# First batch's last sums, turned output and last norm in other PSUM banks, its tail ahead of the second batch's Mamba steps

## The chip, the cores and the metric

The kernel runs on one core of a Trainium2 chip. The metric is the device time of one execution, in microseconds (us). A core has five engines that run their own instruction streams and wait for each other only by semaphores: TensorE (PE in the rows; PEld is its weight load), VectorE (DVE), ScalarE (ACT), GpSimd (POOL) and SyncE (SP, which here only issues DMAs).

## The reference

Two batches (b = 0, 1) of 128 tokens with 256 features go through one block. Cut to what matters:

```python
x = x + xattn(layernorm(x), ctx_2048, mask)        # softmax over 2048 keys, readout
x = x + mamba(layernorm(x), ...)
x = x + moe(layernorm(x), ...)

# mamba: 512 channels, 16 states per channel, 128 steps in time
hidden, gate = split(x @ in_proj_w)
u = silu(conv4(hidden) + conv_b)
dt, B, C = split(u @ x_proj_w); B, C, dt = rms(B), rms(C), rms(dt)
dt = softplus(dt @ dt_proj_w + dt_proj_b)
s = exp(dt * A) * s + dt * u * B;  y = sum_n(s * C)    # scan over time
out = ((y + u * D) * silu(gate)) @ out_proj_w
# moe: softmax router, top 6 of 16 experts, plus one shared expert,
# each silu(x @ w_gate) * (x @ w_up) @ w_down
```

## The kernel before, in words

Each engine has one instruction stream, written out by hand as a long list of calls of small helpers. What an engine does next is set by that list alone, and a step starts when its semaphore waits are met. So an instruction that waits holds back all that stands behind it on its engine.

**Names.** A helper's first argument is the batch, or a running number m of 0 to 15 for the scan steps: m = 8b + 2i + half, with i one of four groups of 128 channels and half one of two groups of eight states. Step m consists of:

- `decays` (ACT, L649, eight ACTIVATEs): exp(dt·A) into the tile dA,
- `inputs(m)` (DVE, L1032): dt·u·B into the PSUM banks 0 and 1 (named work in the rows),
- `recur(m)` (DVE, L1044): the scan itself, into the tile st,
- `times_c(m)` (POOL, L474): times C. For m = 7 and 15 it is `times_c_last` on DVE (L1056, two halves),
- `sum_states(m)` (PE, L1544): eight transposes that add the states up in a PSUM bank.

dA and st have four buffers each: `decays` of step m waits for `recur(m-4)`, and `recur(m)` for `sum_states(m-4)`.

**Batch's preparation.** Before its scans, a batch needs `in_proj`, `conv`, `gate_proj`, `x_proj` on PE; `conv_tanh`, `gate_tanh`, `squares` on ACT; `silu_h` (L966), `gate_sum` (L935) on DVE; two rms factors on POOL (`rsqrt_rms`, L440 and L442); `normed_dt` (L972), `normed_bc` (L977) and, through PE, `dtT_copy` (L983) and `bcT_copy` (L987, after which SP spreads the rows of B and C over all partitions through DRAM); `dt_bias`, `dt_proj` on PE (L1510, L1516); then the softplus: `softplus_exp` on ACT (L620, L622), `softplus_w`, `_rounding`, `_base` on DVE (L992, L996, L1001), `softplus_ln` on ACT (L627), and dt and dt·u (for batch 1 on POOL, L458 and L462). Ln is in another activation table than Exp and Tanh, so an ACT_TABLE_LOAD stands before Ln and another before the next Exp.

**Batch's tail.** After its scans: `gated` (DVE, L1065) in two parts (three channel groups, then the last), `turn_y` (PE, L1558), `yT_copy` (ACT, L697), `out_proj` (PE, L1566), `residual2` and `norm2` (DVE, L1071 to L863), `variance2` (ACT, L615), `xT(2, b)` (PE, L1377), `xT_copy` (ACT, L553), and `router`.

**Experts.** 18 experts or halves of the shared one, in nine pairs per batch: `gate_up` (PE, L1601; in batch 1 L1596 in three passes of a split format), `ffn_tanh` (ACT, L668, and L675 for the up half in batch 0), `twice_silu` (DVE, L1112), `product` (POOL, L494; batch 1 on DVE, L1145), `turn_h` (PE, L1614), `hT_copy` (ACT, L706), `down` (PE, L1627). `route` (DVE, L1080 to L1104) makes the experts' weights from `gate_exp` (ACT, L657). `gate_up` number k goes to one of three banks and waits for `twice_silu(k-3)`.

**What the banks did to the order.** PSUM has eight banks: work 0 to 5, tr_ps, acc_ps. Bank 4 is also called xt_ps and bank 5 tok_ps. Before the change the last channel group's sums of batch 0 (`y_ps(0, 3)`), its turned output, `xT(2, 0)` and the router's logits all lie in bank 4, which batch 1's `x_proj` result (`xp_ps`) also holds until `normed_dt(1)` and `normed_bc(1)` have read it. So `skip_D(0, 3)`, the first write of batch 0's last sums, waits for both (L1527, L1528), and the preparation of batch 1 is listed ahead of the last scan of batch 0. Batch 0's experts then run on PE, ACT and POOL beside batch 1's eight scan steps.

The lists touched by the change are those of POOL (from L497), ACT (from L712), DVE (from L1218) and PE (from L1631).

## Time and profile before

| what | us |
|---|---|
| median of three runs | 173.6 (171.46 to 175.29) |
| the profiled execution's own time | 173.29 |
| its span, first to last instruction | 171.5 |
| time around the span | 1.79 |

The profile is of one execution. A row of its timeline has the start, the length, the engine, the line, the operation with output and inputs, shapes, how many instructions were merged, and in square brackets how long the engine had been idle before it and who released it. A PE fp32 matmul leaves two records, so a count of 8 is four matmuls.

### The profile page before, as it was taken

What the parts mean: (1) busy time and instruction counts of PE and PEld (TensorE: products, weight loads), DVE (VectorE), ACT (ScalarE), POOL (GpSimd) and SP (SyncE); (2) the same over time, 40 slices, a digit from 0 to 9 for tenths busy, and PEclk for the clock granted to TensorE, in tenths of its full rate; (3) what the DMA queues carried; (4) which work ended last, traced back from release to release, by engine and by line L of the source; (5) the groups of instructions that cost most, each with busy time, mean ns of one, the idle gap of its engine ahead of it and who ended that gap; (6) DMA issues with size and microseconds to landing.
All of it is one profiled execution on the core that took longest, in us unless ns stands there. A gap on an engine that the chain in (4) does not pass through costs nothing. (4 is left out here: it accounts for less than half of the span.)

```text
span 171.5 us, 2628 instructions
## 1 busy us (share of the span) xinstructions
PE 157.0 (92%) x816; PEld 121.4 (71%) x816; DVE 122.4 (71%) x234; ACT 104.1 (61%) x286; POOL 80.7 (47%) x67
## 2 busy tenths in 40 slices
PE   6999998999798959996669899999999999999993
PEld 6536765743687838975446577778868999989982
DVE  4437854457988999699628989999975679863520
ACT  2032501139999962547967989996387587782430
POOL 3300214080014756757341389997757945753200
PEclk9999999999969996999999999999999999999999
DMA  4999999501999999920077000000000000000000
GB/s 147 384 359 365 393 392 348 178 0 67 308 398 383 377 385 378 381 92 4 4 211 278 0 4 0 6 0 0 0 4 0 0 0 31 6 0 0 0 6 31
DMA packets 14928, 25.37 MB, mean 148 GB/s; under 512 B 1217, under 2 KB 10177, under 8 KB 14914
## 3 DMA queue, kind: packets, MB, share of 16 engines
q1 hardware_dynamic: 14914, 25.20, 41.7%
q8 instruction: 7, 0.11, 0.3%
q14 instruction: 7, 0.06, 0.1%
HBM read 24.90 MB, written 0.29 MB: 147 GB/s over the span
## 5 line engine op out<-in xcount | busy, mean ns | idle before, releaser
L649 ACT ACTIVATE dA<-dt_sb,negA_sb 128x127 f32<-128x127 f32 x128 | 38.8, 399 | 0.4 <-POOL dt_sb L458 0.4
L1044 DVE TENSOR_TENSOR_SCAN st<-dA,work 128x1024 f32<-128x1024 f32 x16 | 36.5, 2280 | 1.6 <-ACT dA L649 1.1
L474 POOL TENSOR_TENSOR st<-st,bc 128x1024 f32<-128x1024 f32 x7 | 16.5, 2356 | 20.1 <-DVE work L1032 17.6
L1627 PE MATMUL acc_ps<-big,ffn_buf 128*128 128x256 f32 (+1 forms) x100 | 24.2, 381 | 0.5 <-ACT ffn_buf L706 0.5
L1601 PE MATMUL work<-big,xT_sb 128*128 128x352 f32 x72 | 22.9, 461 | 0.0
L483 POOL TENSOR_TENSOR w_lo<-big,w_hi 128x704 fp32r<-128x704 f32 x9 | 16.6, 1852 | 12.3 <-PE work L1596 6.2
L668 ACT ACTIVATE ffn_buf<-work,half_rate 128x176 f32<-128x176 f32 x36 | 14.6, 410 | 10.3 <-PE work L1596 9.1
L1627 PEld LDWEIGHTS acc_ps<-big,ffn_buf 128*128 128x128 f32 (+1 forms) x100 | 18.1, 190 | 3.1 <-ACT ffn_buf L706 1.0
L474 POOL TENSOR_TENSOR st<-st,probs 128x1024 f32<-128x1024 f32 x7 | 16.5, 2359 | 5.2 <-ACT bc L675 2.7
L1544 PE MATMUL work<-ident,st 128*128 128x128 f32 x128 | 16.6, 275 | 2.2 <-POOL st L474 1.9
L1544 PEld LDWEIGHTS work<-ident,st 128*128 128x128 f32 x128 | 14.4, 141 | 4.4 <-POOL st L474 2.3
L1601 PEld LDWEIGHTS work<-big,xT_sb 128*128 128x128 f32 x72 | 13.1, 190 | 6.0 <-issue 0.4
L1112 DVE SCALAR_TENSOR_TENSOR ffn_buf<-ffn_buf,work 128x176 f32<-128x176 f32 x36 | 11.4, 328 | 7.8 <-ACT ffn_buf L668 6.9
L687 ACT CAST w_hi<-big 128x1408 fp32r<-128x1408 f32 x9 | 12.1, 1371 | 3.7 <-DVE st L1044 3.7
L494 POOL TENSOR_TENSOR bc<-ffn_buf,bc 128x352 f32<-128x352 f32 x9 | 12.3, 1368 | 4.2 <-DVE ffn_buf L1112 4.2
L1401 PE MATMUL work<-big,xT_sb 128*128 128x512 f32 x28 | 13.4, 607 | 0.1
L1596 PE MATMUL work<-w_hi,x_hi 128*128 128x352 f32 x36 | 13.1, 365 | 0.0
L1419 PE MATMUL work<-big,probs 128*128 128x256 f32 x48 | 11.6, 390 | 0.8 <-ACT probs L573 0.8
L1123 DVE TENSOR_TENSOR w_lo<-big,w_hi 128x704 fp32r<-128x704 f32 x9 | 9.2, 1020 | 3.8 <-PE work L1596 3.0
L706 ACT COPY ffn_buf<-tr_ps 128x384 f32<-128x384 f32 (+1 forms) x18 | 8.0, 443 | 6.1 <-PE tr_ps L1614 6.0
L1596 PE MATMUL work<-w_hi,x_lo 128*128 128x352 f32 x36 | 11.6, 323 | 0.0
L1596 PE MATMUL work<-w_lo,x_hi 128*128 128x352 f32 x36 | 11.6, 323 | 0.0
(180 smaller groups left out, 281.4 us busy)
## 6 DMA issues: line engine op xcount, KB each, us to landing
big<-in_w SPq DMA_DIRECT2D x9, 704.0 KB, 10.2
big<-in_ctx_t SPq DMA_DIRECT2D x8, 512.0 KB, 7.7
big<-in_ctx_n SPq DMA_DIRECT2D x4, 1024.0 KB, 12.2
big<-in_w SPq DMA_DIRECT2D x6, 384.0 KB, 11.8
...
```

What stands on the lines that cost most here:

```text
L474: g.tensor_tensor(flat, flat, bc_sb[b][:, lo:lo + NH * T], ALU.mult).then_inc(s["mulC_done"], 1)
L483: g.tensor_tensor(w13_lo[:, p % 2, n13 // 2:n13], w13_flat(p)[:, n13 // 2:n13], w13_hi[:, p % 3, n13 // 2:n13].bitcast(F32), ALU.subtract) ...
L494: g.tensor_tensor(h_ring[:, 0, at:at + 2 * I].rearrange("p (e i) -> p e i", e=2), tg[:, k:k + 2, :], up_w[:, k:k + 2, :], ALU.mult).then_i ...
L649: last = a.activation(dA[:, m % 4, n, 1:T], dt_sb[:, b, i, 1:T], ACT.Exp, scale=negA_sb[:, i, nn:nn + 1])
L668: a.activation(tg[:, k % 4, :], gu_ps(k)[:, 0:I], ACT.Tanh, scale=half_rate[:, b:b + 1])\
L687: a.copy(w13_hi[:, p % 3, :], w13_flat(p)).then_inc(s["hi_ready"], 1)
L1044: v.tensor_tensor_scan(st[:, m % 4].rearrange("p n t -> p (n t)"), dA[:, m % 4].rearrange("p n t -> p (n t)"), in_ps, 0.0, ALU.mult, ALU.a ...
L1401: last = t_.matmul(sc_ps(b, j), xT_sb[:, b, c, :], ctxT_sb(b)[:, j, c, :], start=False, stop=(c == KD - 1))
L1544: last = t_.matmul(y, st[:, m % 4, n, :], ident[:, :], start=False, stop=(half == 1 and n == NH - 1), is_transpose=True)
L1596: last = t_.matmul(gu_ps(k)[:, 0:2 * I], x_part, w_part, start=(c == 0 and w_part is w_hi and x_part is xh), stop=(c == KD - 1 and x_part ...
L1601: last = t_.matmul(gu_ps(k)[:, 0:2 * I], xT_sb[:, b, c, :], w13_sb(p)[:, c, e, :], start=(c == 0), stop=(c == KD - 1))
L1627: last = t_.matmul(acc_ps[:, b * D:(b + 1) * D], hT[0:m, k % 2, q * P:(q + 1) * P], w2_sb(p)[0:m, q, :], start=(c == 0), stop=(c == ENDS[- ...
```

## The change

Four things are put elsewhere: batch 0's last sums and the last part of its turned output go from bank 4 to bank 2, its xT(2, 0) and its router logits from bank 4 to bank 1. Banks 0 and 1 take the scan inputs and bank 2 takes batch 1's dt, so waits change with it:

```diff
         def y_ps(b, lo, hi):
             if lo == CT - 1:
-                return work[:, 0, lo * P:hi * P] if b else xt_ps[:, 0:P]
+                return work[:, 0, lo * P:hi * P] if b else work[:, 2, 0:P]
...
         def yT_ps(b, lo, hi):
             if not b and lo:
-                return xt_ps[:, P:2 * P]
+                return work[:, 2, P:2 * P]
...
         def xT_ps(l, b):
-            return work[:, 1, 0:D] if l == 2 and b else xt_ps[:, 0:D]
+            return work[:, 1, 0:D] if l == 2 else xt_ps[:, 0:D]
 
         def lg_ps(b):
-            return work[:, 2, D:D + E] if b else xt_ps[:, D:D + E]
+            return work[:, 2, D:D + E] if b else work[:, 1, D:D + E]
...
             def normed_dt(b):
                 dve.wait_ge(s["rr_ready"], 2 * b + 1)
+                dve.wait_ge(s["ss_ready"], 3 * (b + 1))
...
                 elif m == 2 * CT:
                     dve.wait_ge(s["dtu1_ready"], 1)
+                if m == 2 * CT:
+                    dve.wait_ge(s["ex_ready"], 1)
...
                 if l == 2 and b == 0:
-                    pe.wait_ge(s["dtn_ready"], B)
-                    pe.wait_ge(s["bcn_ready"], B)
+                    pe.wait_ge(s["scan_done"], 2 * CT)
...
             def dt_bias(b):
-                pe.wait_ge(s["x1_ready"], b + 1)
                 if not b:
+                    pe.wait_ge(s["x1_ready"], 1)
                     pe.wait_ge(s["hpad_dve"], 1)
+                else:
+                    pe.wait_ge(s["yT_ready"], 2)
...
                 if i == CT - 1 and not b:
-                    pe.wait_ge(s["dtn_ready"], B)
-                    pe.wait_ge(s["bcn_ready"], B)
+                    pe.wait_ge(s["x1_ready"], B)
...
                     elif k == 2:
-                        pe.wait_ge(s["ex_ready"], 1)
+                        pe.wait_ge(s["dtn_ready"], B)
+                        pe.wait_ge(s["bcn_ready"], B)
```

The call lists of four engines are written in another order. SP's is the same. Of the lists the diff shows here the lines of the turning point on ACT and two on POOL:

```diff
+            decays(0, 3, 1)
             conv_tanh(1, 0)
+            gate_tanh(1)
             squares(1)
-            gate_tanh(1)
-            decays(0, 3, 1)
-            softplus_exp(1)
-            softplus_ln(1)
-            load_exp()
...
+            times_c(6)
             rsqrt_rms(1, 0)
             rsqrt_rms(1, 1)
-            times_c(6)
```

Line numbers of the changed kernel are three higher from the middle of the file on (L1044 becomes L1047, L1065 becomes L1068). Three places of the order follow.

**VectorE, end of batch 0's scans.** st is the output of a scan, work of `inputs`, u_sb of `silu_h(1, 0)`, sg_sb<-work of `gated`, dtn of `normed_dt(1)`. Before:

```order
L1032 TENSOR_TENSOR work<-bc0,dtu_sb 128x1024
L966 SCALAR_TENSOR_TENSOR u_sb<-th,work 128x512
L1044 SCALAR_TENSOR_TENSOR st<-dA,work 128x1024
L1032 TENSOR_TENSOR work<-bc0,dtu_sb 128x1024
L935 SCALAR_TENSOR_TENSOR sg_sb<-thg,tr_ps 128x512
L972 TENSOR_SCALAR dtn<-work,rr 128x128
L1065 SCALAR_TENSOR_TENSOR sg_sb<-work,sg_sb 128x384
L983 COPY dtT<-tr_ps 128x128
L977 TENSOR_TENSOR bcn<-work,rr 128x32
L1044 SCALAR_TENSOR_TENSOR st<-dA,work 128x1024
L992 TENSOR_SCALAR cg<-thg 128x512
L1056 TENSOR_TENSOR st<-st,bc0 128x512 x2
```

and now:

```order
L1035 TENSOR_TENSOR work<-bc0,dtu_sb 128x1024
L1047 SCALAR_TENSOR_TENSOR st<-dA,work 128x1024
L1035 TENSOR_TENSOR work<-bc0,dtu_sb 128x1024
L966 SCALAR_TENSOR_TENSOR u_sb<-th,work 128x512
L1047 SCALAR_TENSOR_TENSOR st<-dA,work 128x1024
L1059 TENSOR_TENSOR st<-st,bc0 128x512 x2
L1068 SCALAR_TENSOR_TENSOR sg_sb<-work,sg_sb 128x384
L1068 SCALAR_TENSOR_TENSOR sg_sb<-work,sg_sb 128x128
L973 TENSOR_SCALAR dtn<-work,rr 128x128
L978 TENSOR_TENSOR bcn<-work,rr 128x32
L935 SCALAR_TENSOR_TENSOR sg_sb<-thg,tr_ps 128x512
L984 COPY dtT<-tr_ps 128x128
```

`recur(6)` no longer stands behind `silu_h(1, 0)`, and `recur(7)`, its product with C and both parts of `gated` stand ahead of `normed_dt(1)`.

**TensorE, batch 0's last sums to its last norm.** L1544 (now L1547) is `sum_states(6)` and `(7)`, L1487 (L1489) turns dt, L1516 (L1520) is `dt_proj(1)`, L1566 (L1569) `out_proj`, L1377 (L1379) `xT(2, 0)`. Before:

```order
L1487 MATMUL tr_ps<-ident,dtn 128x128
L1516 MATMUL work<-dtT,dtw_sb 128x128 x4
L1558 MATMUL work<-ident,sg_sb 128x128 x3
L1493 MATMUL acc_ps<-ident,bcn 32x128
L1531 MATMUL work<-diag_D,u_sb 128x128
L1544 MATMUL work<-ident,st 128x128 x16
L1558 MATMUL work<-ident,sg_sb 128x128
L1566 MATMUL work<-outw_sb,u_sb 128x256 x4
L1377 MATMUL work<-ident,xn_sb 128x128 x2
```

and now:

```order
L1547 MATMUL work<-ident,st 128x128 x16
L1561 MATMUL work<-ident,sg_sb 128x128 x4
L1569 MATMUL work<-outw_sb,u_sb 128x256 x3
L1489 MATMUL tr_ps<-ident,dtn 128x128
L1569 MATMUL work<-outw_sb,u_sb 128x256
L1514 MATMUL work<-pick,row_parts 128x512
L1520 MATMUL work<-dtT,dtw_sb 128x128 x4
L1495 MATMUL acc_ps<-ident,bcn 32x128
L1379 MATMUL work<-ident,xn_sb 128x128 x2
```

`dt_proj(1)` and the turns before it, which stood ahead of the sums, now stand behind `out_proj` of batch 0.

**ScalarE, from batch 1's softplus to its first decays.** th, thg and the two L627 rows are the softplus, u_sb is `yT_copy(0)` and `(1)`, L649 is `decays(1, 0, 0)`, sc is `gate_exp(0)`. Before:

```order
L620 ACTIVATE th<-work 128x512
L622 ACTIVATE thg<-th 128x512
L627 ACT_TABLE_LOAD
L627 ACTIVATE th<-cg 128x128
L627 ACTIVATE th<-cg 128x384
L634 ACT_TABLE_LOAD
L697 COPY u_sb<-work 128x384
L697 COPY u_sb<-work 128x128
L649 ACTIVATE dA<-dt_sb,negA_sb 128x127 x8
L615 ACTIVATE xn_sb,mv<-xn_sb 128x256
L553 COPY xT_sb<-work 128x256
L657 ACTIVATE sc,exs<-work,nlg,rstd 128x16
```

and now, from the variance on:

```order
L615 ACTIVATE xn_sb,mv<-xn_sb 128x256
L620 ACTIVATE th<-work 128x512
L622 ACTIVATE thg<-th 128x512
L553 COPY xT_sb<-work 128x256
L627 ACT_TABLE_LOAD
L627 ACTIVATE th<-cg 128x128
L627 ACTIVATE th<-cg 128x384
L657 ACT_TABLE_LOAD
L657 ACTIVATE sc,exs<-work,nlg,rstd 128x16
L668 ACTIVATE ffn_buf<-work,half_rate 128x176
L675 ACTIVATE bc0<-work,rate_sq 128x176
L668 ACTIVATE ffn_buf<-work,half_rate 128x176
```

The softplus and both table loads now stand between batch 0's variance and its `gate_exp(0)`, and `decays(1, 0, 0)` follows after two experts' tanhs (the row after one more L675). The explicit load of the Exp table (L634) stays in the list, but now in the middle of batch 0's decays, so batch 1's softplus is followed by a load that the build puts before `gate_exp(0)`.

## Rows read from the trace of the kernel before

**Rows 1.** The page, its part 1: busy time of each engine.

```profile
PE 157.0 (92%) x816; PEld 121.4 (71%) x816; DVE 122.4 (71%) x234; ACT 104.1 (61%) x286; POOL 80.7 (47%) x67
```

**Rows 2.** Windows: stretch, its length, busy us (instructions) of PE, PEld, DVE, ACT, POOL, clock, DMA.

```profile
84.00:92.00 8.00, 6.03 (x26) 4.25 (x27) 2.93 (x18) 5.45 (x18) 3.73 (x6) 1.00 0.66 204
92.00:118.00 26.00, 25.54 (x124) 18.87 (x123) 25.13 (x28) 24.48 (x81) 20.94 (x11) 1.00 0.05 20
133.00:164.10 31.10, 31.06 (x185) 28.91 (x184) 20.04 (x55) 18.67 (x37) 16.26 (x12) 1.00 0.02 5
```

**Rows 3.** Chain that ended last, in order of time: start, us, what.

```profile
122.84 2.29 DVE st L1044
...
128.66 1.74 PE work L1566 x8
```

**Rows 4.** Timeline, DVE at the end of batch 0's scans.

```profile
72.78 0.69 DVE L966 SCALAR_TENSOR_TENSOR u_sb<-th,work 128x512 f32<-128x512 f32 x1 [1.45 <-ACT th L602]
75.69 1.23 DVE L1032 TENSOR_TENSOR work<-bc,dtu_sb 128x1024 f32<-128x1024 f32 x1
78.66 2.29 DVE L1044 TENSOR_TENSOR_SCAN st<-dA,work 128x1024 f32<-128x1024 f32 x1
81.38 1.28 DVE L1056 TENSOR_TENSOR st<-st,bc 128x512 f32<-128x512 f32 x2
```

**Rows 5.** Timeline, PE and DVE from the last sums of batch 0 to its residual.

```profile
82.11 1.26 PE L1544 MATMUL work<-ident,st 128*128 128x128 f32 x8 [0.20 <-DVE st L1056]
84.24 0.33 PE L1558 MATMUL work<-ident,sg_sb 128*128 128x128 f32 x1 [0.87 <-DVE sg_sb L1065]
84.88 1.99 PE L1566 MATMUL work<-outw_sb,u_sb 128*128 128x256 f32 x8 [0.31 <-ACT u_sb L697]
86.91 0.42 DVE L1071 SCALAR_TENSOR_TENSOR x_sb<-work,x_sb 128x256 f32<-128x256 f32 x1 [2.54 <-PE work L1566]
```

**Rows 6.** Timeline, batch 1's dt from its turn on PE to its decays on ACT.

```profile
77.83 0.33 PE L1487 MATMUL tr_ps<-ident,dtn 128*128 128x128 f32 x1 [0.99 <-DVE dtn L972]
78.54 1.16 PE L1516 MATMUL work<-dtT,dtw_sb 128*128 128x128 f32 x8 [0.38 <-DVE dtT L983]
79.74 0.60 ACT L620 ACTIVATE th<-work 128x512 f32<-128x512 f32 x1 [1.11 <-PE work L1516]
81.02 1.28 ACT L627 ACT_TABLE_LOAD   x1
82.31 0.72 ACT L627 ACTIVATE th<-cg 128x128 f32<-128x128 f32 x2
83.05 1.28 ACT L634 ACT_TABLE_LOAD   x1
85.36 2.44 ACT L649 ACTIVATE dA<-dt_sb,negA_sb 128x127 f32<-128x127 f32 x8 [0.37 <-POOL dt_sb L458]
```

**Rows 7.** Timeline, router to the second half of batch 1's first scans.

```profile
90.13 0.36 ACT L657 ACTIVATE sc<-work,nlg,rstd 128x16 f32<-128x16 f32 x1 [1.24 <-DVE nlg L1083]
92.17 1.23 DVE L1032 TENSOR_TENSOR work<-probs,dtu_sb 128x1024 f32<-128x1024 f32 x1
93.56 2.28 DVE L1044 TENSOR_TENSOR_SCAN st<-dA,work 128x1024 f32<-128x1024 f32 x1
97.77 2.28 DVE L1044 TENSOR_TENSOR_SCAN st<-dA,work 128x1024 f32<-128x1024 f32 x1
```

**Rows 8.** Timeline, ACT's two tanh pairs ahead of decays, and a wait of DVE.

```profile
96.10 0.41 ACT L668 ACTIVATE ffn_buf<-work,half_rate 128x176 f32<-128x176 f32 x1
...
97.27 2.44 ACT L649 ACTIVATE dA<-dt_sb,negA_sb 128x127 f32<-128x127 f32 x8
...
100.77 0.34 DVE L1112 SCALAR_TENSOR_TENSOR ffn_buf<-ffn_buf,work 128x176 f32<-128x176 f32 x1 [0.73 <-ACT bc L675]
```

**Rows 9.** Windows of one us around batch 1's in_proj (columns as in rows 2).

```profile
60.00:61.00 1.00, 0.11 (x1) 0.00 (x0) 1.00 (x2) 1.00 (x5) 1.00 (x1) 1.00 1.04 389
65.00:66.00 1.00, 1.00 (x7) 1.00 (x6) 1.00 (x1) 0.00 (x0) 1.00 (x1) 0.50 1.06 379
```

More of the change, by code:

```diff
@@ L531, in _ @@
             product(6)
+            product(7)
             low(0)
@@ L534, in _ @@
             rsqrt_var(2, 1)
-            product(7)
             product(8)
@@ L734, in _ @@
             pT_copy(1, 1)
+            decays(0, 1, 0)
             pT_copy(1, 2)
-            decays(0, 1, 0)
             pT_copy(1, 3)
@@ L1278, in _ @@
             inputs(6)
-            silu_h(1, 0)
             recur(6)
             inputs(7)
+            silu_h(1, 0)
+            recur(7)
+            times_c_last(0)
+            gated(0)
+            gated(1)
+            normed_dt(1)
+            normed_bc(1)
             gate_sum(1)
-            normed_dt(1)
-            gated(0)
             dtT_copy(1)
-            normed_bc(1)
-            recur(7)
+            residual2(0)
+            norm2(0)
+            bcT_copy(1)
             softplus_w(1)
-            times_c_last(0)
             softplus_rounding(1)
             softplus_base(1)
-            gated(1)
-            bcT_copy(1)
-            residual2(0)
-            norm2(0)
             route(0)
@@ L1319, in _ @@
             inputs(13)
+            twice_silu(12)
             recur(13)
-            twice_silu(12)
             twice_silu(13)
+            twice_silu(14)
             inputs(14)
@@ L1325, in _ @@
             inputs(15)
-            twice_silu(14)
             recur(15)
@@ L1329, in _ @@
             times_c_last(1)
+            twice_silu(15)
             gated(3)
@@ L1656, in _ @@
             in_proj(0)
+            gate_proj(0, 0)
+            conv(0)
             mask_bias(1, 1)
-            conv(0)
-            gate_proj(0, 0)
+            gate_proj(0, 1)
             x_proj(0)
-            gate_proj(0, 1)
             scores(1, 1)
@@ L1688, in _ @@
             skip_D(0, 2)
-            gate_proj(1, 1)
-            x_proj(1)
             sum_states(4)
             sum_states(5)
-            turn_dt(1)
-            dt_proj(1)
-            turn_y(0)
-            turn_bc(1)
+            gate_proj(1, 0)
+            x_proj(1)
+            gate_proj(1, 1)
             skip_D(0, 3)
@@ L1699, in _ @@
             sum_states(7)
+            turn_y(0)
             turn_y(1)
             out_proj(0)
+            turn_dt(1)
             out_proj(1)
+            dt_bias(1)
+            dt_proj(1)
+            turn_bc(1)
             xT(2, 0)
-            skip_D(1, 0)
             router(0)
@@ L1711, in _ @@
             turn_h(0, 0)
+            gate_up(0, 2, 1)
             down(0, 0)
-            gate_up(0, 2, 1)
             gate_up(0, 3, 0)
             gate_up(0, 3, 1)
+            gate_up(0, 4, 0)
+            turn_h(0, 1)
             sum_states(8)
-            turn_h(0, 1)
-            gate_up(0, 4, 0)
+            down(0, 1)
             gate_up(0, 4, 1)
-            down(0, 1)
+            turn_h(0, 2)
             gate_up(0, 5, 0)
             sum_states(9)
-            turn_h(0, 2)
+            skip_D(1, 1)
+            turn_h(0, 3)
             gate_up(0, 5, 1)
-            turn_h(0, 3)
             gate_up(0, 6, 0)
-            skip_D(1, 1)
-            down(0, 2)
+            sum_states(10)
             gate_up(0, 6, 1)
             gate_up(0, 7, 0)
-            sum_states(10)
+            down(0, 2)
+            turn_h(0, 4)
+            down(0, 3)
+            gate_up(0, 7, 1)
+            gate_up(0, 8, 0)
+            gate_up(0, 8, 1)
             sum_states(11)
             skip_D(1, 2)
-            turn_h(0, 4)
-            down(0, 3)
+            sum_states(12)
+            sum_states(13)
             turn_h(0, 5)
-            gate_up(0, 7, 1)
-            gate_up(0, 8, 0)
-            sum_states(12)
             down(0, 4)
-            sum_states(13)
-            gate_up(0, 8, 1)
             skip_D(1, 3)
+            turn_y(2)
             sum_states(14)
-            turn_y(2)
             sum_states(15)
```

127 lines of the change are left out of this document (64 added, 63 removed).

## The prediction

> **What bounds the kernel now.** I read the busy shares first, then the windows by stage, the chain that ended last, and the timeline of the stretch that the change rewrites. On the page no engine is full over the whole span except PE in name: 157.0 of 171.5 us, with DVE at 122.4 [rows 1]. By stage it is plainer. From 133 to 164 us PE is busy 31.06 of 31.10 us: batch 1's experts are bound by PE alone [rows 2]. From 92 to 118 us three engines are nearly full at once: PE 25.54, DVE 25.13 and ACT 24.48 of 26 us [rows 2]. From 84 to 92 us none is: DVE works 2.93 of 8 us [rows 2]. The chain says which engine decides: it runs over DVE's scans until 125.13 and over batch 1's tail with its output product at 128.66 [rows 3]; then come PE's matmuls of the third window [rows 2]. So the end is the end of `recur(15)`, 125.13, plus some 46 us of fixed work: 171.5 − 125.1 = 46.4. The order behind `recur(15)` on PE keeps the same items: the turned output, the last `down`s of batch 0, `xT(2, 1)`, then batch 1's experts. The question is therefore one number: when does `recur(15)` end after the change?
>
> **Part 1, batch 0's scans and tail come earlier.** Before, `recur(6)` cannot start until `silu_h` is through (72.78 + 0.69, with some overlap 73.4), and that had waited 1.45 us for a tanh [rows 4]. `recur(7)` starts at 78.66, though `inputs(7)` ended at 76.92: batch 1's small steps stand between [rows 4]. Now `inputs(6)`, which ended 1.45 before `silu_h` at 71.33, is followed by the scan (2.28, to 73.6), `inputs(7)` (1.23, to 74.9), `silu_h` (to 75.5, its tanh now stands behind one more group of decays and ends about 73.6 in place of 72.75, still in time), `recur(7)` to 77.8, the two products with C (1.28) to 79.1. That is 3.5 us earlier than 82.66. The last half sum takes some 0.6 more: 79.7 in place of 83.37 (82.11 + 1.26) [rows 5]. `gated` now follows at once; before it came 0.5 us late behind the softplus. From the start of `turn_y` to that of `out_proj` I keep 0.64 (84.24 to 84.88) [rows 5]: 80.1 to 80.75. `out_proj`'s eight records (1.99 us) are parted by the turn of dt, 0.15: end at 82.9 in place of 86.87. `residual2` starts at 83.0 in place of 86.91, **3.9 us earlier** [rows 5].
>
> PE supports this only just: conv(1) (to 72.2), `sum_states(3)` to `(5)` at about 1 us each, the gate and x projections (2.4 us) bring it to 77.8 before `sum_states(6)`, with 1.3 us in hand before the last product.
>
> **Part 2, batch 1's preparation comes later.** `turn_dt` ran at 77.83 [rows 6]. Now it stands behind three quarters of `out_proj` and runs at 82.3. From it to `dt_proj` 0.71 (77.83 to 78.54), so 83.0; but `out_proj(1)` and `dt_bias` end at 83.2, then `dt_proj` to 84.3. On ACT the variance (0.5, from 84.15) comes first, so the Abs starts at 84.65 in place of 79.74 [rows 6]: **4.9 us later**. Abs and Exp 1.28 (79.74 to 81.02), the copy of xT 0.37, a table load 1.28, Ln 0.74 with its start gap, a table load 1.28 [rows 6]: 84.65 + 1.28 + 0.37 + 1.28 + 0.74 + 1.28 = 89.6. Then `gate_exp` can start: 89.6 in place of 90.13, only 0.5 us earlier [rows 7]. The 3.9 us shrink to 0.5 on the two loads and the Ln, which before lay beside batch 0's last sums and cost nothing.
>
> The skill has a rule against this order. Row and rule first: the load before Ln started at 81.02 and took 1.28 us, and Ln followed at 82.31, with no gap to speak of [rows 6]. The Trainium skill (ScalarE: Activation LUTs, What ACT_TABLE_LOAD costs) puts a switch at about 2.66 us, a load of 1.28 and a drain of 1.38. By that the two switches on the path would cost 2.8 us more; the trace shows no drain, and my sum has none.
>
> **Part 3, batch 1's scans.** `inputs(8)` started 2.04 us after `gate_exp` (90.13 to 92.17, through the router's small steps) [rows 7], so 91.7 now. Its new wait for the exponential is met there anyway, since `route` stands ahead. dt and dt·u on POOL (1.26 each behind Ln, whose end is 88.3) are ready at 90.9, and the spread rows of B are 0.35 us later than before, not the last to come. But the scan needs `decays(1, 0, 0)`. Before, these eight ran at 85.36, in ACT's idle time [rows 6]. Now they come behind `gate_exp` and two experts' tanhs: 89.6 + 0.45 + 2 × 0.58 + 2.44 = 93.7, a pair at 0.58 from 96.10 to 97.27 for two [rows 6 to 8]. `recur(8)` starts at 93.7 in place of 93.56: **0.15 later**.
>
> From there ACT has 2.44 us more to do in a stretch where it was idle 1.52 of 26 us [rows 2]. Its list to the fourth `twice_silu` is tanh pair, decays, tanh pair, h copy, tanh pair: 93.7 + 0.58 + 2.44 + 0.58 + 0.42 + 0.58 = 98.3, and `recur(9)`, which stands behind that `twice_silu`, starts at 98.65 in place of 97.77 [rows 7]: 0.9 late. Two groups of decays, a copy and two pairs later (98.6 + 4.88 + 0.45 + 1.16 = 105.1 to 105.5) DVE waits again, some 0.4; before it had a wait of 0.73 of its own there [rows 8], so `recur(11)` is 0.6 late. From then on ACT is ahead: each step asks for 2.44 + 1.16 + 0.45 = 4.05 us of ACT and 2.28 + 1.3 + 0.6 = 4.2 of DVE. One `twice_silu` (0.25 in effect) that stood ahead of `recur(11)` now stands behind it. `recur(15)` ends 0.6 + 0.25 = **0.85 later**, at 126.0. PE is 2.5 us ahead of it with batch 0's first experts (the xT copy ends at 86.3, before it 88.9), but the items behind `recur(15)` are the same, so that head start is waited away.
>
> **Part 4, the rest.** Moves ahead of 46 us (the mask row, the gate tanh before the squares, D's diagonal) give some 0.4 us by putting `gate_sum` ahead of the rms factors; an added table load of 1.28 among batch 0's decays delays ACT's xT copy at 63.43 by 0.2, hidden at the conv. Bounds −0.4 to +0.5, taken as 0, because part 1 is held by PE from in_proj(1) on. The reordered `down`s and turns after 133 us keep PE's sum; bounds −0.5 to +0.5 for a changed wait, taken as 0. POOL's `times_c(6)` ahead of the rms factors costs nothing: it ends at 77.2, before the squares at 78.3.
>
> **The sum.** 173.29 (the profiled run's own time, 0.3 under the median of 173.6) + 0.85 = **174.1**. A measurement of this kernel can tell about 2% from no change: below 170.1 is faster, above 177.1 slower.
>
> **Rivals.**
> (a) *The 3.9 us carry through*: 173.29 − 3.9 = 169.4. It needs batch 1's preparation off the path. For it: DVE is idle 5 of 8 us from 84 to 92 [rows 2]. Against: the softplus chain on ACT is serial, and I find no slack in it.
> (b) *PE is the bound in the middle*, so its head start of 2.5 us counts: 170.8. For it: PE 25.54 of 26 [rows 2]. Against: the chain at 122.84 is DVE's [rows 3], and PE's busy time includes waiting in its pipe.
> (c) *Lockstep of ACT and DVE*, the slower side. The place is the lists from `recur(9)` to `recur(15)`: each `twice_silu` stands ahead of a scan and behind a tanh, and each tanh behind a group of decays. I reckon 4.05 against 4.2 us a step. If ACT's step is longer by 0.6 (a product on POOL or a `gate_up` that comes late; once before it cost DVE 0.73 [rows 8]), every one of seven scans waits: 0.15 + 7 × 0.6 = 4.4, 177.7. It decides from 0.15 us more per step on.
> (d) *The clock of PE.* In batch 1's in_proj the granted clock was 0.50, the 1.2 GHz level, after PE had been busy 0.11 us of the one from 60 to 61 [rows 9]. The new order leaves PE thin from 82 to 86.5. Half clock for the 4 us of such a stretch would add up to 2.1 us to `dt_proj` or the first experts: 176.2.
> (e) *The drain*: 174.1 + 2 × 1.38 = 176.9 if each of the two loads holds ACT 1.38 us more. The rule is the one of the skill page above, and the start of Ln at 82.31 speaks against it [rows 6].
>
> **How the numbers follow.** Forecast (within about 1.5 us of 174.1) 0.54; (a) 0.12; (b) 0.11; (c) 0.12; (d) 0.08; (e) 0.03. Faster is (a), 0.12; slower is (c), 0.12; the others, 0.76, are within 2%. The range leaves out (a) and the far half of (c): 170.6 to 177.0.
>
> **What would show it.** Right: `residual2(0)` at about 83, `gate_exp(0)` at 89 to 90 directly behind an ACT_TABLE_LOAD, the first scan of batch 1 at about 93.7 with ACT's decays as releaser, a short DVE wait for ACT before the second, and the last scan's end near 126. Wrong: the first expert `twice_silu` well ahead of 91, or batch 1's first scan before 92 (then a or b); DVE waits of over 0.3 us for L668 before every scan (c); granted clock under 1 between 80 and 92 (d); a gap of over 1 us behind a table load (e).

## The result and the profile after

The changed kernel takes **173.69 us** (median of 15 runs, 173.05 to 174.54), the kernel before 174.18 in the runs beside it (15 runs, 171.46 to 176.34). The ratio of the two is 1.0057 with a 95% interval of 1.0033 to 1.0081; it is taken over the runs within 1.5% of each kernel's fastest, which leaves out eight of before's fifteen (174.18 and up) and none of after's. The medians of all fifteen lie the other way, by 0.49 us, and the changed kernel measured once more (after_again, below) has a ratio of 1.0011 (0.9959 to 1.0063). So this is no change at the 2% line, and its sign is not settled. The forecast was 174.1 and no change. Note the spreads: before scatters over 4.9 us, after over 1.5 here, but over 3.9 in after_again (172.72 to 176.66). Part of that scatter, TensorE's clock, turned out to matter for what the change is worth.

The page of the profiled execution (own time 173.05, span 171.3 us), part 1, answering to [rows 1]:

```profile
PE 158.0 (92%) x816; PEld 122.1 (71%) x816; DVE 123.9 (72%) x234; ACT 105.2 (61%) x287; POOL 78.5 (46%) x67
```

The windows of [rows 2], now of the changed kernel (length, busy us of PE, PEld, DVE, ACT, POOL, granted clock, DMA):

```profile
84.00:92.00 8.00, 6.49 (x21) 4.06 (x22) 4.59 (x17) 7.85 (x19) 3.84 (x6) 0.79 0.67 213
92.00:118.00 26.00, 24.68 (x113) 17.45 (x113) 24.95 (x27) 24.06 (x82) 20.97 (x11) 1.00 0.05 17
133.00:164.10 31.10, 31.03 (x185) 28.92 (x184) 20.19 (x54) 18.35 (x37) 14.77 (x11) 1.00 0.02 5
```

From 84 to 92 ACT, which had 5.45 us of work, is now full with 7.85 of 8, and the granted clock is 0.79 where it was 1.00. Batch 0's last scan and product on DVE, against [rows 4]:

```profile
73.50 1.23 DVE L1035 TENSOR_TENSOR work<-bc,dtu_sb 128x1024 f32<-128x1024 f32 x1
74.64 0.68 DVE L966 SCALAR_TENSOR_TENSOR u_sb<-th,work 128x512 f32<-128x512 f32 x1
75.24 2.28 DVE L1047 TENSOR_TENSOR_SCAN st<-dA,work 128x1024 f32<-128x1024 f32 x1
77.55 1.30 DVE L1059 TENSOR_TENSOR st<-st,bc 128x512 f32<-128x512 f32 x2
```

The silu of batch 1 (L966) waits for nothing, and `recur(7)` starts 3.42 us earlier. The tail on PE, and the residual, against [rows 5]:

```profile
77.82 1.91 PE L1547 MATMUL work<-ident,st 128*128 128x128 f32 x16
79.57 0.87 PE L1561 MATMUL work<-ident,sg_sb 128*128 128x128 f32 x4
80.63 1.56 PE L1569 MATMUL work<-outw_sb,u_sb 128*128 128x256 f32 x6 [0.18 <-ACT u_sb L697]
82.14 0.60 PE L1569 MATMUL work<-outw_sb,u_sb 128*128 128x256 f32 x2
82.77 0.42 DVE L1074 SCALAR_TENSOR_TENSOR x_sb<-work,x_sb 128x256 f32<-128x256 f32 x1
```

The residual starts 4.14 us earlier. What follows it on PE and ACT, against [rows 6]:

```profile
82.03 0.27 PE L1489 MATMUL tr_ps<-ident,dtn 128*128 128x128 f32 x1
82.79 1.05 PE L1520 MATMUL work<-dtT,dtw_sb 128*128 128x128 f32 x8
83.89 0.42 ACT L615 ACTIVATE xn_sb<-xn_sb 128x256 f32<-128x256 f32 x1 [3.14 <-DVE xn_sb L863]
84.30 0.58 ACT L620 ACTIVATE th<-work 128x512 f32<-128x512 f32 x1
85.82 1.28 ACT L627 ACT_TABLE_LOAD   x1
87.11 0.72 ACT L627 ACTIVATE th<-cg 128x128 f32<-128x128 f32 x2
87.85 1.28 ACT L657 ACT_TABLE_LOAD   x1
90.86 2.43 ACT L649 ACTIVATE dA<-dt_sb,negA_sb 128x127 f32<-128x127 f32 x8
```

And the router with batch 1's first two scans, against [rows 7] and the wait of [rows 8]:

```profile
89.15 0.36 ACT L657 ACTIVATE sc<-work,nlg,rstd 128x16 f32<-128x16 f32 x1
91.71 1.23 DVE L1035 TENSOR_TENSOR work<-probs,dtu_sb 128x1024 f32<-128x1024 f32 x1
93.32 2.29 DVE L1047 TENSOR_TENSOR_SCAN st<-dA,work 128x1024 f32<-128x1024 f32 x1 [0.15 <-ACT dA L649]
97.75 0.34 DVE L1115 SCALAR_TENSOR_TENSOR ffn_buf<-ffn_buf,work 128x176 f32<-128x176 f32 x1 [0.52 <-ACT bc L675]
98.27 2.29 DVE L1047 TENSOR_TENSOR_SCAN st<-dA,work 128x1024 f32<-128x1024 f32 x1 [0.18 <-issue]
```

So 4.14 us at the residual are 0.98 at `gate_exp` (89.15, before 90.13) and 0.24 at `recur(8)`. The first table load now has 84.30 to 85.82 ahead of it on ACT, and the second ends as `gate_exp` starts: both stand on the path. Windows of one us, for [rows 9]:

```profile
65.00:66.00 1.00, 1.00 (x6) 1.00 (x6) 1.00 (x1) 0.00 (x0) 1.00 (x1) 0.50 1.05 389
88.00:89.00 1.00, 1.00 (x3) 0.50 (x3) 0.00 (x0) 1.00 (x1) 1.00 (x1) 0.50 1.01 242
```

The half clock around 65 is in both kernels' profiles; the one at 88 (0.50, the 1.2 GHz level, after PE had waited 1.51 us for the xT copy) is new:

```profile
85.86 0.62 PE L1577 MATMUL work<-gw_sb,xT_sb 128*128 128x16 f32 x4 [1.51 <-ACT xT_sb L553]
```

### The profile page after: what moved, and what is told of

Same layout as the page of the kernel before. It is cut to its first block, busy times and chain, and to the rows that moved or that the text cites. A ratio compares the mean times of both kernels' runs of the same rounds, so it can differ in the third digit from the quotient of the medians.

```text
span 171.3 us, 2631 instructions
## 1 busy us (share of the span) xinstructions
PE 158.0 (92%) x816; PEld 122.1 (71%) x816; DVE 123.9 (72%) x234; ACT 105.2 (61%) x287; POOL 78.5 (46%) x67
## 4 chain that ended last, share of the span: by engine, by line
PE 64%; ACT 17%; SPq 5%; DMA 5%; DVE 3%; issue 3%; POOL 1%; DVEq 0%; ACTq 0%
PE work L1605 14%; PE acc_ps L1631 12%; PE work L1600 10%; ACT dA L649 8%; PE work L1547 7%; DMA chan_sb<-in_chan 5%; PE work L1469 3%; PE tr_ps L1618 3%; PE acc_ps L1440 3%; SPq L345 3%; PE work L1421 2%; PE work L1569 2%; PE tr_ps L1452 2%; ACT probs L562 2%; ACT probs L573 1%
## 5 line engine op out<-in xcount | busy, mean ns | idle before, releaser
L649 ACT ACTIVATE dA<-dt_sb,negA_sb 128x127 f32<-128x127 f32 x128 | 38.7, 402 | 0.0
L1047 DVE TENSOR_TENSOR_SCAN st<-dA,work 128x1024 f32<-128x1024 f32 x16 | 36.5, 2282 | 1.8 <-ACT dA L649 0.8
L1605 PE MATMUL work<-big,xT_sb 128*128 128x352 f32 x72 | 25.1, 489 | 1.3 <-issue 1.3
L483 POOL TENSOR_TENSOR w_lo<-big,w_hi 128x704 fp32r<-128x704 f32 x9 | 16.0, 1777 | 12.0 <-PE work L1600 8.8
L1605 PEld LDWEIGHTS work<-big,xT_sb 128*128 128x128 f32 x72 | 13.6, 200 | 8.8 <-issue 3.8
L1547 PE MATMUL work<-ident,st 128*128 128x128 f32 x128 | 15.9, 273 | 0.9 <-POOL st L474 0.9
L1547 PEld LDWEIGHTS work<-ident,st 128*128 128x128 f32 x128 | 14.4, 141 | 2.0 <-POOL st L474 1.0
L1421 PEld LDWEIGHTS work<-big,probs 128*128 128x128 f32 x48 | 8.8, 193 | 3.4 <-ACT probs L573 2.5
```

Source lines behind the costliest of these rows:

```text
L483: g.tensor_tensor(w13_lo[:, p % 2, n13 // 2:n13], w13_flat(p)[:, n13 // 2:n13], w13_hi[:, p % 3, n13 // 2:n13].bitcast(F32), ALU.subtract) ...
L649: last = a.activation(dA[:, m % 4, n, 1:T], dt_sb[:, b, i, 1:T], ACT.Exp, scale=negA_sb[:, i, nn:nn + 1])
L1047: v.tensor_tensor_scan(st[:, m % 4].rearrange("p n t -> p (n t)"), dA[:, m % 4].rearrange("p n t -> p (n t)"), in_ps, 0.0, ALU.mult, ALU.a ...
L1421: last = t_.matmul(ro_ps(b) if b or c >= group else tr_ps[:, 0:D], pT_sb[:, c, :], ctxN_sb(b)[:, c, :], start=(c % group == 0), stop=(c % ...
L1547: last = t_.matmul(y, st[:, m % 4, n, :], ident[:, :], start=False, stop=(half == 1 and n == NH - 1), is_transpose=True)
L1605: last = t_.matmul(gu_ps(k)[:, 0:2 * I], xT_sb[:, b, c, :], w13_sb(p)[:, c, e, :], start=(c == 0), stop=(c == KD - 1))
```

## The experiments

**How they are compared.** The first scan of an execution starts anywhere from 46.5 to 48.2 us, so a table of intervals between scans says more than spans. Columns: granted clock from 58 to 70 and from 84 to 92, then us from the start of `recur(0)` to that of `recur(7)`, from there to `recur(8)`, from there to `recur(15)`, and the sum, all from the one profiled execution; last the median of the runs. ("Dip" stands below for a stretch at half clock.) A dip that the columns leave out lies between 46 and 52 us, in ten of the 14 profiles; it costs the scans nothing (30.38 in the first interval with it in before_late_decays, 30.38 without it in noln_before).

```
kernel              clock      0->7   7->8   8->15  0->15   median
before              0.86 1.00  31.86  14.90  29.28  76.04   (174.18)
noln_before         1.00 1.00  30.38  14.47  29.32  74.17   172.52
before_late_decays  1.00 0.79  30.38  17.93  29.81  78.12   176.01
before_hold         1.00 0.79  30.40  16.17  29.74  76.31   172.51
after               0.86 0.79  28.70  18.08  29.15  75.93   173.69
after_again         1.00 0.79  28.73  18.37  29.12  76.22   173.83
fill_after          1.00 1.00  28.70  17.79  29.13  75.62   173.27
noln_after          1.00 0.79  28.70  18.37  29.15  76.22   173.62
fill_noln_after     1.00 1.00  28.74  16.95  28.91  74.60   172.35
decays_first        1.00 0.79  28.72  17.53  30.35  76.60   175.39
fill_decays_first   1.00 1.00  28.71  17.53  30.54  76.78   175.66
prep_first          1.00 1.00  28.68  17.32  29.15  75.15   172.66
prep_first_noload   1.00 1.00  28.71  17.32  29.11  75.14   173.75
prep_first_hold     1.00 1.00  28.70  17.32  29.15  75.17   173.18
```

The kernel before ran beside each batch: 173.84 beside the first four (noln_after, noln_before, before_late_decays, fill_after), 173.65 beside the next four (after_again, fill_noln_after, decays_first, fill_decays_first), 173.93 beside prep_first and prep_first_noload, 173.79 beside the last two.

**noln_after and noln_before: what do the table loads cost?** Batch 1's dt is computed with Tanh in place of Ln, so its values are other ones, and no table is switched.

```diff
-                    a.activation(th[:, part, :], cg[:, part, :], ACT.Ln)
+                    a.activation(th[:, part, :], cg[:, part, :], ACT.Tanh if b else ACT.Ln)
```

In noln_before the `load_exp()` behind `softplus_ln(1)` goes too.

> The changed kernel with Tanh in place of Ln in batch 1's softplus, so that the two table loads around it go (Tanh is in the same table as Exp); the output of batch 1 is another. Theory H (the head start of batch 0's tail is given back on ScalarE, between batch 1's Exp and gate_exp(0)): gate_exp(0) starts about 1.3 us earlier than 89.15 (then bound by VectorE's softplus steps at 87.8), the first scan of batch 1 about 0.8 us before 93.32 (the spread rows of B or dt*u come last, at 90.4 or so), and the whole is 0.6 to 1.2 us faster than the changed kernel: ratio to the kernel before 0.999 to 1.002. Rival M (TensorE is the bound of the middle): no change in the time against the changed kernel, ratio 1.005 to 1.007. Rival D (the loads cost a drain of 1.38 each besides): 2 to 4 us faster, ratio 0.985 to 0.995.

> The kernel before with the same replacement of Ln and without the load of the Exp table behind it; batch 1's output is another. Theory H: the loads lay beside other work there, so nothing: ratio 0.998 to 1.002. Rival (the loads cost something in both orders): 1 us or more faster, ratio under 0.995.

In the changed kernel `gate_exp` came 12.47 us after `recur(7)` in place of 13.91 (13.80 in after_again): 1.33 to 1.44 earlier, as theory H had it. Its earlier scan and its 0.6 to 1.2 us did not come: `recur(8)` stands at 18.37, and the time hardly moved (173.62; ratio to before 0.9959, 0.9914 to 1.0004), because the second experts' tanh then waited for PE, whose gate and up products ran at half clock. ACT, noln_after:

```profile
89.04 0.37 ACT L657 ACTIVATE sc<-work,nlg,rstd 128x16 f32<-128x16 f32 x1 [1.06 <-DVE nlg L1086]
91.89 0.41 ACT L668 ACTIVATE ffn_buf<-work,half_rate 128x176 f32<-128x176 f32 x1 [1.61 <-PE work L1605]
92.48 2.43 ACT L649 ACTIVATE dA<-dt_sb,negA_sb 128x127 f32<-128x127 f32 x8
```

The decays that `recur(8)` needs stand behind that tanh. In the kernel before, the loads give 0.43 us between `recur(7)` and `recur(8)`: they are nearly hidden there. Its median fell by more (172.52, ratio 0.9904, 0.9859 to 0.9949), which by its number is the rival's case and not theory H's. The table shows that its profile also lacks the 1.48 us of the first interval, which no load touches. That was the first hint of what before_hold takes up. Why its ten runs held so few long ones is not shown.

**fill_after and fill_noln_after: the clock, alone and with the loads.** Six products of the identity (12 records) into a free bank keep PE at work while it waits ahead of `router(0)`.

```diff
+            def fill(n):
+                pe.wait_ge(s["bcT_ready"], B)
+                for _ in range(n):
+                    t_.matmul(acc_ps[:, 0:P], ident[:, :], ident[:, :], start=True, stop=True)
...
             xT(2, 0)
+            fill(6)
             router(0)
```

> The changed kernel with six matmuls of ident by ident (12 records, 1.4 us, into the idle part of acc_ps, behind bcT_copy(1)) in TensorE's idle stretch ahead of router(0); nothing computed changes. It keeps TensorE busy in the 1.5 us before 85.85. If the granted clock falls to 0.5 at 87.3 because of that gap, it stays at 1.00 now and gate_up number 2 starts 1 to 1.5 us earlier than 90.44. Theory H: the time stays all the same, since batch 0's head start is waited away at the twice_silus: ratio 1.004 to 1.007. Rival C (the half clock from 87.3 to 90.6 costs time): 0.7 to 1.5 us faster, ratio 0.997 to 1.002.

> The changed kernel with both edits: the twelve idle matmul records ahead of the first router, and Tanh in place of Ln in batch 1's dt (its values are other), so that no table is loaded there. Theory 1 (ScalarE's chain of preparation, loads included, sets recur(8), and without the fill the half clock ate the gain): gate_exp about 12.5 after recur(7), the scaled tanhs don't wait for TensorE, recur(8) 16.5 to 17.0 after recur(7) where the fill alone had 17.8, and the median 0.8 to 1.2 us under the fill alone, about 172.3. Theory 2 (something else, as the spread rows or TensorE's order, ends last at recur(8)): recur(8) 17.5 to 17.8 after recur(7), and the median within 0.4 of the fill alone's 173.3.

With the fill the granted clock from 84 to 92 is 1.00; the first eight records of the experts take 2.61 us where they took 3.90. Alone it gives 0.3 to 0.6 us at `recur(8)` (17.79 against 18.08 and 18.37), and 173.27 us (ratio 0.995, 0.9917 to 0.9984). That is 0.4 us under the changed kernel: more than theory H's nothing, less than rival C's 0.7 to 1.5. Together with the missing loads `recur(8)` comes another 0.84 earlier, 16.95, as theory 1 had it, and the median 0.92, 172.35. PE, then ACT, fill_noln_after:

```profile
85.86 1.60 PE L1638 MATMUL acc_ps<-ident 128*128 128x128 f32 x12
87.86 2.61 PE L1605 MATMUL work<-big,xT_sb 128*128 128x352 f32 x8
```
```profile
89.35 0.37 ACT L657 ACTIVATE sc<-work,nlg,rstd 128x16 f32<-128x16 f32 x1 [1.06 <-DVE nlg L1086]
91.10 2.44 ACT L649 ACTIVATE dA<-dt_sb,negA_sb 128x127 f32<-128x127 f32 x8
```

So the loads on the path cost 1.3 to 1.4 us and not 2.56: without them `gate_exp` waits 1.06 for the router's maximum on DVE.

**before_late_decays: the other thing that the change moves.** The kernel before, with batch 1's first decays put behind the first experts' tanhs, as the change has them.

```diff
             yT_copy(1)
-            decays(1, 0, 0)
             variance2(0)
...
             ffn_tanh(0, 0, 1)
+            decays(1, 0, 0)
             decays(1, 0, 1)
```

> The kernel before with decays(1, 0, 0) moved behind the first two experts' tanhs on ScalarE, as in the changed kernel, and nothing else. Theory H: these decays run at 92.7 to 95.1 in place of 85.4, the first scan of batch 1 starts at about 95.1 in place of 93.56, and the end is 1.2 to 1.6 us later: ratio 1.006 to 1.010. Rival M (TensorE bound in the middle): 0 to 0.3 us later, ratio 0.999 to 1.002.

It took 176.01 us (ratio 1.0141, 1.0087 to 1.0195, above theory H's 1.006 to 1.010 and far from rival M's), and `recur(8)` came 3.03 us later. Not all of that is the decays. PE and DVE, before_late_decays:

```profile
83.75 3.45 PE L1566 MATMUL work<-outw_sb,u_sb 128*128 128x256 f32 x8 [0.31 <-ACT u_sb L697]
95.45 2.29 DVE L1044 TENSOR_TENSOR_SCAN st<-dA,work 128x1024 f32<-128x1024 f32 x1 [1.49 <-ACT dA L649]
```

The output product took 1.99 us in [rows 5]; here the clock was 0.50 to 0.56 from 84 to 87, and the residual is 9.72 after `recur(7)` in place of 8.25. That is 1.47, and 1.56 are left for the decays, which the scan's wait of 1.49 for them bears out: they had run in ACT's idle time, and on the path 2.44 us of them cost 1.5.

**decays_first and fill_decays_first: can the decays go ahead of the tanhs?**

```diff
             gate_exp(0)
+            decays(1, 0, 0)
             ffn_tanh(0, 0, 0)
             ffn_tanh(0, 0, 1)
-            decays(1, 0, 0)
...
-            twice_silu(0)
             inputs(8)
-            twice_silu(1)
+            twice_silu(0)
             recur(8)
+            twice_silu(1)
```

> The changed kernel with batch 1's first decays put ahead of the first experts' two scaled tanhs on ScalarE, and VectorE's inputs(8) and recur(8) each one place earlier among the activations' products. Theory 1 (recur(8) waits on ScalarE's row of gate_exp, two tanhs and decays): decays start 1.4 us earlier, recur(8) bounded then by inputs(8) and by dtu, 17.0 to 17.6 after recur(7) where the changed kernel has 18.1; down(0) of the first experts comes up to 1.5 us later, hidden behind TensorE's gate_ups. recur(8) to recur(15) 29.1 to 29.6; the median 0 to 0.6 us under the changed kernel. Theory 2 (middle is held by TensorE's sum of work, not by the scans): recur(8) earlier but recur(15) at the same distance from recur(7), 47.2, and the median within 0.2.

> decays_first with the twelve idle records as well. Theory 1: recur(8) 16.8 to 17.4 after recur(7), recur(15) 46.0 to 46.6 after recur(7) (fill alone 46.9, the changed kernel 47.2), the median about 172.8, a ratio to before of about 0.993. Theory 2: recur(15) 46.9 after recur(7) as with the fill alone, and its median, 173.3.

`recur(8)` came earlier (17.53, in the range for decays_first and 0.13 past it for fill_decays_first), and the kernels were slower all the same: 175.39 (ratio 1.011, 1.0059 to 1.0161) and 175.66 (1.0102, 1.0063 to 1.0141). The edit moves the decays and DVE's products together, and the two were not tried apart. The later products of DVE hold PE up, and what PE then lacks comes back at `recur(9)`, which is 5.9 to 6.1 us behind `recur(8)` in place of 4.95. In the version with the fill the gap only changed its place. PE:

```profile
89.27 1.35 PE L1605 MATMUL work<-big,xT_sb 128*128 128x352 f32 x4
93.35 4.07 PE L1605 MATMUL work<-big,xT_sb 128*128 128x352 f32 x8 [2.73 <-DVE ffn_buf L1115]
```

and the windows of one us behind it:

```profile
94.00:95.00 1.00, 1.00 (x3) 0.67 (x2) 1.00 (x1) 1.00 (x4) 0.00 (x0) 0.50 0.00 0
```

After 2.73 us without work the clock is 0.50, and eight records take 4.07 us. Neither theory had this. The medians are 0.8 and 1.4 us above the profiled executions' own times (174.56 and 174.29); where that part is lost stays open.

**prep_first: the change's banks and early scans, with batch 1's preparation back in front.** ACT had 3.14 us of idle time ahead of the norm (83.89 above). Batch 1's Abs, Exp, load and Ln go there.

```diff
 PE
-            out_proj(0)
             turn_dt(1)
-            out_proj(1)
+            turn_bc(1)
             dt_bias(1)
             dt_proj(1)
-            turn_bc(1)
+            out_proj(0)
+            out_proj(1)
             xT(2, 0)
 ACT
             yT_copy(1)
-            variance2(0)
             softplus_exp(1)
-            xT_copy(2, 0)
             softplus_ln(1)
+            variance2(0)
+            xT_copy(2, 0)
             gate_exp(0)
 DVE
             gated(0)
+            gate_sum(1)
             gated(1)
             normed_dt(1)
             normed_bc(1)
-            gate_sum(1)
             dtT_copy(1)
+            bcT_copy(1)
+            softplus_w(1)
             residual2(0)
             norm2(0)
-            bcT_copy(1)
-            softplus_w(1)
```

> The changed kernel (its banks, its earlier scans, sums and turned output) with batch 1's preparation put back ahead of batch 0's output projection: TensorE turns dt and B/C and makes dt's product before out_proj(0), ScalarE makes Abs, Exp and Ln of batch 1 in the 3.14 us that it waits for the norm, VectorE's gate_sum(1) fills its 0.46 wait. Theory 1 (recur(8) hangs on the chain residual2, norm, Abs, Exp, table load, Ln, table load, gate_exp, and one load and the softplus can lie beside the output projection): residual2(0) 1.3 to 1.9 later than in the changed kernel (7.5 after recur(7) there, 9 to 9.5 here), Abs 1.5 to 2 earlier, gate_exp 12.3 to 12.8 after recur(7) (13.9 there), recur(8) 16.3 to 17.0 (18.1 to 18.4 there), and the median 0.8 to 1.6 us under the changed kernel, near 172.4. Theory 2 (TensorE's order holds the middle, so a later residual2 and later gate_ups cost what they are late): recur(8) no earlier than 18, the median 0.5 to 1.5 above the changed kernel.

> prep_first without the table load in the middle of batch 0's decays (59.93 for 1.28 us in the changed kernel's trace, with the exponential's table already active). ScalarE then waits 3.66 us for TensorE's product soon after (67.58). Theory 1 (ScalarE has slack there): all scans of batch 0 at the same distances, the median within 0.3 of prep_first. Theory 2 (the decays ahead of recur(5) are the late input): 0.5 to 1.3 us less.

The residual was 8.87 after `recur(7)`, 1.34 later than in the changed kernel, Abs 1.91 earlier, `gate_exp` 12.41 after `recur(7)`, all as theory 1 had them (its 9 to 9.5 for the residual's own place was missed by 0.13). `recur(8)` at 17.32 missed its 16.3 to 17.0 by 0.3. DVE, then ACT, prep_first:

```profile
84.28 0.42 DVE L1074 SCALAR_TENSOR_TENSOR x_sb<-work,x_sb 128x256 f32<-128x256 f32 x1
```
```profile
82.56 0.60 ACT L620 ACTIVATE th<-work 128x512 f32<-128x512 f32 x1 [1.59 <-PE work L1520]
83.83 1.28 ACT L627 ACT_TABLE_LOAD   x1
86.52 1.28 ACT L657 ACT_TABLE_LOAD   x1
87.82 0.36 ACT L657 ACTIVATE sc<-work,nlg,rstd 128x16 f32<-128x16 f32 x1
89.68 0.41 ACT L668 ACTIVATE ffn_buf<-work,half_rate 128x176 f32<-128x176 f32 x1 [0.48 <-PE work L1605]
90.27 2.43 ACT L649 ACTIVATE dA<-dt_sb,negA_sb 128x127 f32<-128x127 f32 x8
```

The first load is now off the path; the tanhs wait 0.22 and 0.48 for PE's products, which start 11.62 us after `recur(7)`, 0.5 later than in the changed kernel (11.08). The median is 172.66 (12 runs, 172.49 to 174.89), 1.0 under the changed kernel's 173.69; the ratio to before, 0.999 (0.9945 to 1.0034), does not show a gain, and prep_first_hold has 173.18 with the same intervals. What is shown is the place of the scan, 0.8 to 1.1 us earlier. prep_first_noload drops a table load among batch 0's decays (59.93 in the changed kernel). The intervals are the same to 0.04 us, which is theory 1's; its median of 173.75 is 1.1 above prep_first's, outside theory 1's 0.3 and on the far side from theory 2, from runs that part into 172.2 to 172.5 and 173.7 to 174.8, and says that these medians are good to about 1 us. The load costs nothing that the profile shows.

**before_hold and prep_first_hold: the clock in batch 1's input projection.** By then three profiles showed two values for the same stretch of the same order: 31.86 us from `recur(0)` to `recur(7)` with a granted clock of 0.86 from 58 to 70, and 30.38 twice at 1.00. The last two kernels put ten idle records into PE's gap ahead of `sum_states(2)`.

```diff
+            def hold(n):
+                pT_copied(pe, 1, KB - 1)
+                for _ in range(n):
+                    t_.matmul(acc_ps[:, 0:P], ident[:, :], ident[:, :], start=True, stop=True)
...
             skip_D(0, 1)
+            hold(5)
             sum_states(2)
```

> The kernel before with ten idle matmul records (five fp32 products of the identity, into a bank that nobody holds there) in TensorE's 1.49 us gap ahead of sum_states(2), so that the clock granted for batch 1's input projection doesn't depend on the gap. Theory 1 (the profiled execution of before holds a 1.45 us wait of VectorE, 72.78, that belongs to its half clock of 63.5 to 67 alone: two other profiles of kernels with the same order up to recur(7), with full clock there, have 30.38 from recur(0) to recur(7) where it has 31.86): projection 2.0 to 2.1 us long and not 3.54, recur(0) to recur(7) 30.4, recur(7) to recur(8) 14.9, recur(0) to recur(8) 45.3 (the changed kernel: 46.8 at either clock), the median 0.7 to 1.5 us under before, at 172.3 to 172.9, and so under the changed kernel. Theory 2 (the wait has another cause, or the fill delays the sums): 31.9 again, the median within 0.3 of before.

> prep_first with the same ten records at the same place. Theory 1 (with silu_h(1, 0) behind recur(6), as in the changed kernel, that stretch's clock no longer reaches a scan: 28.70 from recur(0) to recur(7) in the changed kernel's profile at half clock and 28.7 in six others at full clock): recur(0) to recur(7) 28.7, recur(8) 17.3 and recur(15) 46.5 after recur(7), the median within 0.3 of prep_first, 172.4 to 173.0. Theory 2 (the runs of prep_first at 174 to 174.9 are those at half clock there): none above 173.5 and a median of 172.6 or less.

before_hold: 172.51 us (12 runs, 171.43 to 174.14), ratio 0.9956 (0.9917 to 0.9995). Of the 23 runs of before beside it 7 lay above 175.2, of its own none above 174.2; under 172.4 lay 1 of 23, and 4 of 12. These counts alone do not tie the long runs to the gap that was filled: noln_before, without a fill, had none above 173.7 in 10 runs. PE and DVE, before_hold:

```profile
60.11 1.28 PE L1634 MATMUL acc_ps<-ident 128*128 128x128 f32 x10
64.04 2.05 PE L1438 MATMUL acc_ps<-xT_sb,inw_sb 128*128 128x128 f32 x16 [0.46 <-ACT xT_sb L553]
```
```profile
71.47 0.69 DVE L966 SCALAR_TENSOR_TENSOR u_sb<-th,work 128x512 f32<-128x512 f32 x1
```

The same projection in the profile of before:

```profile
63.85 3.54 PE L1438 MATMUL acc_ps<-xT_sb,inw_sb 128*128 128x128 f32 x16 [0.46 <-ACT xT_sb L553]
```

It took 1.49 us more there, and DVE's silu had the wait of 1.45 of [rows 4], which is now gone: 30.40 to `recur(7)`, as theory 1 had it. That the half clock costs this is shown. That the fill keeps it away is likely and not shown by one profile, since the same gap without a fill went both ways. PE, noln_before:

```profile
62.62 1.09 PE L1543 MATMUL work<-ident,st 128*128 128x128 f32 x8 [1.50 <-POOL st L474]
64.88 2.05 PE L1437 MATMUL acc_ps<-xT_sb,inw_sb 128*128 128x128 f32 x16 [0.46 <-ACT xT_sb L553]
```

The 14.90 behind `recur(7)` did not come in before_hold, because in this execution the other dip (0.50 to 0.71 from 88 to 92) fell on the first experts. ACT, before_hold:

```profile
90.58 0.41 ACT L668 ACTIVATE ffn_buf<-work,half_rate 128x176 f32<-128x176 f32 x1 [1.28 <-PE work L1601]
92.47 0.41 ACT L668 ACTIVATE ffn_buf<-work,half_rate 128x176 f32<-128x176 f32 x1 [1.19 <-PE work L1601]
```

`twice_silu` stands ahead of the scan, so that costs 1.27 (16.17). In the changed kernel's order both dips are nearly free. The first costs nothing: 28.70 at 0.86, 28.73 at 1.00 in after_again. The windows of the two:

```profile
58.00:70.00 12.00, 9.44 (x63) 8.31 (x62) 11.49 (x11) 8.31 (x25) 7.82 (x5) 0.86 1.05 379
```
```profile
58.00:70.00 12.00, 9.42 (x73) 8.21 (x72) 11.49 (x11) 9.75 (x30) 7.55 (x6) 1.00 1.05 379
```

prep_first_hold, one run at 264.42 us apart, ran from 172.26 to 175.76 with the intervals of prep_first to 0.02 us: theory 1, though its median of 173.18 lies 0.5 above prep_first's and not within 0.3. Its three runs from 174.5 to 175.8 rule theory 2 out, and what sets those apart was not profiled.

## Why the prediction was right or wrong

**The time and the sign of the effect.** 174.1 was forecast, 173.69 came, and part of that nearness is luck. The forecast is a shift of +0.85 on one profiled execution of 173.29, which lies 0.89 under before's median of 174.18; on that median the same shift gives 175.0. From one profiled execution to the other the time went from 173.29 to 173.05, a shift of −0.24. So the sum was 1.1 us too long, by less than the scatter of one kernel's runs, and parts 3 and 4 below say where. The skeleton held: batch 0's tail comes some 4 us earlier, and nearly all of it is spent on batch 1's softplus, two table loads and decays that used to lie beside that tail.

**Part 1.** Residual at 83.0 forecast, 82.77 measured; `recur(7)` some 3.4 earlier. The places were right, the reading of one row was not. I took the 1.45 us wait of [rows 4] as part of the kernel. It belongs to executions in which PE has half clock in batch 1's input projection. Without it (before_hold, and the two profiles at 30.38) the change brings `recur(7)` 1.7 us forward, not 3.2. [Rows 9] showed the half clock right there, and I used them for rival (d) only. This is the step that failed: a wait was counted as the kernel's own that is there in one execution and absent in another. One profiled execution could not show it alone.

**What this makes of the result.** Put together from intervals, before with full clock throughout has 30.38 + 14.90 + 29.28 = 74.6 us from first to last scan, with the first dip 76.0, with the second 76.3. The changed kernel has 75.9 and 76.2. So by intervals the change loses about 1.5 us against an execution of before without a dip and nothing against one with one of these two dips. No profile of before itself at full clock was taken, and the 74.6 is composed. The runs point the same way, with a smaller number: of the 108 runs of before beside the experiments 18 have a mean clock of 1.00, and their median is 172.6 (171.85 to 173.84), 1.1 us under the changed kernel's 173.69. The lowest runs are 171.46 before and, with after_again, 172.72 after.

**Part 2.** Abs 84.30 (forecast 84.65), `gate_exp` 89.15 (89.6), right behind a load. The loads' worth was taken as their full 2.56 us; noln_after and fill_noln_after give 1.3 to 1.4 at `gate_exp`, and 0.84 at the scan, since DVE's router maximum and PE come next. The rest of the 2.56 is found as waits for DVE that the loads had covered, 1.06 ahead of `gate_exp` and 0.23 ahead of the softplus' last step. The Trainium skill (ScalarE: Activation LUTs, What ACT_TABLE_LOAD costs) has a drain of 1.38 us beside each load. Here Ln starts at 87.11 behind a load that ran from 85.82 for 1.28: no drain, and with the loads gone the gain and the two waits (1.33 + 1.06 + 0.23 = 2.62) make two bare loads and no more.

**Part 3.** `inputs(8)` 91.71 (forecast 91.7), `recur(8)` 93.32 (93.7), `recur(9)` 98.27 (98.65, 0.50 late and not 0.88). Then the sum was mis-sized: I had 0.85 at the end of `recur(15)` (126.0), and it ended at 124.76, 0.37 before the old 125.13. From `recur(8)` on it is 29.15 against 29.28. `recur(9)` loses 0.74, but from it to `recur(10)` the change gains 1.14: DVE's wait of 0.73 there [rows 8] is gone, and two products of the experts stand elsewhere. `recur(10)` stands at 102.02 in place of 102.66, and the five scans behind it lose 0.27. I had let a wait remain there because ACT's list looked longer than DVE's; it ended in time.

**Part 4.** The start gave 0.26 (first scan at 46.54, before 46.80), well within what executions scatter. From `recur(15)` to the last tanh of ACT it is 41.62 in place of 41.28, 0.34 more, and in all ten profiles of the new order it lies between 41.57 and 41.64: the end costs a third of a microsecond. Where in those 41 us it arises was not tried. The errors, 0.4 too much up to `recur(8)` (0.26 of it the start), 0.8 too much from there to `recur(15)` and 0.3 too little at the end, cancel only in part; the other 0.2 of the 1.1 us lie behind the last tanh or in rounding.

**The rivals.** (a), the 3.9 carry through: no, for the reason of part 2. (b), PE bounds the middle: PE started the experts 3.1 us earlier (86.32, before 89.42) and then had a gap of 1.03 at 94.91. (c), lockstep: [rows 8]'s kind of wait is there once, 0.52, not before every scan. (d), half clock after the thin stretch: it happened, between 87 and 91, and eight records took 3.90 us in place of 2.61, 1.3 more; but PE had a head start to lose, and fill_after puts the price at 0.3 to 0.6. (e), the drain: no.

What was not tried: the new banks with the old order, or the new order with the old banks. The waits that guard the banks hang together with the order, so neither half stands alone. Every new order here uses the new banks.
